# Layer 1's first edge pass: every third product for the second pass made by POOL instead of DVE

## The chip, the cores and the metric

One core of one Trainium2 chip. The metric is the device time of one execution in microseconds, median of several runs.

## The reference

Two graph layers run one behind the other, each on the normalised and rectified output so far, and each is added to it. Layer 0 is attention over 10,000 edges between 625 nodes, then a feed-forward net. Layer 1, where the change is, computes for each edge a message from the source node's row and a filter W of the edge, and sums the messages by target node:

```python
sj = xs[idx_j]; vj = xv[idx_j]
o0a = sj * Y0
o0b = jnp.einsum('efi,ei->ef', vj, Yv) / np.sqrt(3.0)
ova = sj[:, :, None] * Yv[:, None, :]
ovb = vj * Y0
m_s = s2 * W[:, :2 * F]
m_v = (v2.reshape(e, 2 * F, 3) * W[:, 2 * F:4 * F, None]).reshape(e, 6 * F)
agg = jax.ops.segment_sum(x_ij, idx_i, num_segments=n)
```

A node has 128 scalars (`xs`) and 128 vectors of three components (`xv`). `ovb` times its filter is three products of 128 columns for each edge, one for each component. Two of them are what the change is about.

## The kernel before, in words

The program is written by hand: five instruction streams (SyncE's queue SP, POOL, ScalarE = ACT, DVE, PE) that meet at counting semaphores. `S("name")` is one of them, and `wait_ge(S("name"), n)` holds an engine until it has reached n. No scheduler moves anything.

Layer 1's edges are sorted by target and cut into 84 chunks (`CH`) of 128 edges, one edge a partition. A slot row holds an edge's target, source, direction and filter; a chunk's 128 slot rows lie in `w_buf(c)`, in 32 homes (`WR`) used in turn, loaded by SP (L534). The homes are in many tensors (WO, HN, H0, BIG, WP), so that rows of one line in the profile have different names. POOL gathers the source nodes' rows by index from DRAM, `x_table`, into `xg[:, c % XR]` (L649): six homes (`XR`), each with a scalar and three vector components of 128 columns. Two gathers share one semaphore, `x_in0` to `x_in2`, and the wait of an even chunk is for both: it starts only when its own gather and that of the odd chunk behind it have landed.

**The first pass**, c from 0 to 83, makes the messages in `M`, three homes of seven blocks. For a chunk, DVE in this order:

- L1294, two products of the scalar with filters (count `t_done`); waits for the gather, and for PE to be done with chunk c-3
- L1297, second term of the dot product with the direction (ACT has made the first, L832, count `dot_a`)
- L1283, `keep_vectors(c - 1)`: the product of components two and three of chunk c-1 with their filter, 2 x 128 columns, into `vector_kept(c - 1)`. It counts `read_done`. It is the last reader on DVE of the chunk's source rows and of its filter rows
- L1302, third term of the dot product; it waits for L1297
- L1274, the one-hot of the targets, in even chunks (ACT makes the odd ones, L837 and L842)
- L1307, two more products, which waits for L1302 (count `m_done`)

ACT makes the first term for chunk c+1 (L832, which waits until PE is done with chunk c-2), and three scalings for chunk c (L854). PE multiplies the one-hot with `M` and adds up by node in PSUM: L1616, 512 columns, waits for L854; L1619, 256 columns, waits for L1307 and counts `agg1_mm`.

`read_done` frees two things. POOL starts gather c only when `read_done` has reached c-5, so when chunk c-6's product is made (the sixth home is then free). SP loads slot rows c when it has reached c-31.

**The second pass** has no gathers: PE multiplies a one-hot of DVE's with `vector_kept(c)` (L1629), which lies in PART2 (BIG), ARENA or MAXIMA for early chunks, and in the chunk's own filter rows for the last 32. Between the passes ACT and DVE copy sums out of PSUM over `xg` and `M` (`agg1`).

Of the kernel before, what the change touches and what calls it, by code (L numbers as in the profile page):

```python
# [5 lines left out]
def gnn_two_layer_kernel(nc: bass.Bass, A: dict, out: bass.AP, debug=False):  # L6
# [4 lines left out]
    ALU = mybir.AluOpType  # L11
# [4 lines left out]
    P = 128  # L16
# [5 lines left out]
    C = A["L1_gnn_W_in2f_s"].shape[0]  # L22
# [14 lines left out]
    CH0, CH = CHS  # L37
# [15 lines left out]
    WR = 32  # L53
    XR = 6
# [20 lines left out]
    with ctx:  # L75
# [105 lines left out]
        xg = carve(XR * 4 * C).rearrange("p (w j f) -> p w j f", w=XR, j=4)  # L181
# [42 lines left out]
        head_half = sb("head_half", [P, 2, 2, H], BF16)  # L224
# [74 lines left out]
        def S(name):  # L299
            if name not in sems:  # L300
                sems[name] = ctx.enter_context(nc.semaphore(name))
            return sems[name]
# [77 lines left out]
        def w_landed(c):  # L380

            return S(f"w_in{c % WR // 8}"), 16 * len([n for n in range(CH) if n // WR <= c // WR and n % WR // 8 == c % WR // 8])

        def w_part(c):

            return w_buf(c)[:, W1:SW]

        def unit(c, i):

            return w_buf(c)[:, 3 + i:4 + i]  # L390
# [16 lines left out]
        def x_landed(c):  # L407

            return S(f"x_in{c % XR // 2}"), 32 * (c // XR + 1)

        def vector_kept(c):

            return (kept[c] if c + WR < CH else w_part(c)[:, 0:2 * C]).rearrange("p (i f) -> p i f", i=2)
# [21 lines left out]
        def _(sp):  # L435
# [41 lines left out]
            for u in range(SU):  # L477
                t, a = u // 2, u % 2
                n = min(NH, N - a * NH)
# [16 lines left out]
            for q in range(QUADS0):  # L496
                for n in range(q * KT * W1_PIECES // QUADS0, (q + 1) * KT * W1_PIECES // QUADS0):
                    k, at = n // W1_PIECES, slice(n % W1_PIECES * D, (n % W1_PIECES + 1) * D)
# [30 lines left out]
            sp.wait_ge(S("w1_mm"), FT)  # L529
            for c in range(CH):  # L530
                if c >= WR:
                    sp.wait_ge(S("read_done"), c - WR + 1)
                    sp.wait_ge(S("agg1_mm"), c - WR + 1)
                sp.dma_start(w_buf(c), slots_dram[1][c * P:(c + 1) * P, :]).then_inc(S(f"w_in{c % WR // 8}"), 16)  # L534
            sp.dma_start(keys[:, :], slots_dram[1][0:CH * P, 0:1].rearrange("(c p) w -> p (c w)", p=P),
# [9 lines left out]
        def _(pool):  # L545
# [8 lines left out]
            for k in range(2):  # L554
                ins = pool.iota(pos_all[:, k, :], pattern=[[P - EP, EC]], base=SLOTS_END[k], channel_multiplier=1)
# [15 lines left out]
            for z in range(2):  # L571
                ins = pool.iota(iota_m[:, z:CH0:2], pattern=[[1 - 2 * z, PAIRS]], base=z * (CH0 - 1), channel_multiplier=0,
                                allow_small_or_imprecise_dtypes=True)
# [15 lines left out]
            for i in range(2):  # L589
                for z in range(2):  # L590
                    a = 64 * i + 32 * z
# [9 lines left out]
            for c in range(EC):  # L601
                pool.indirect_dma_start(  # L602
                    out=slots_dram[0][:, :], out_offset=bass.IndirectOffsetOnAxis(ap=pos_all[:, 0, c:c + 1], axis=0),
# [6 lines left out]
            for c in range(CH0):  # L610
                k = c // 4
# [9 lines left out]
            for c in range(CH0):  # L621
                if c == VR:
# [6 lines left out]
                    for n in range(PADS):  # L629
                        pool.indirect_dma_start(  # L630
                            out=slots_dram[1][:, :], out_offset=bass.IndirectOffsetOnAxis(ap=pad_pos[:, n:n + 1], axis=0),
# [6 lines left out]
            for c in range(EC):  # L638
                pool.wait_ge(S("biased"), c + 1)
                pool.indirect_dma_start(  # L640
                    out=slots_dram[1][:, :], out_offset=bass.IndirectOffsetOnAxis(ap=pos_all[:, 1, c:c + 1], axis=0),
                    in_=stage(c), in_offset=None).then_inc(scattered(c)[0], 16)

            pool.wait_ge(S("st_x"), 16 * TILE_PIECES)
            for c in range(CH):
                pool.wait_ge(*w_landed(c))
                if c >= XR:
                    pool.wait_ge(S("read_done"), c - XR + 1)
                pool.indirect_dma_start(  # L649
                    out=xg[:, c % XR, :, :].rearrange("p j f -> p (j f)"), out_offset=None, in_=x_table[:, :],  # L650
                    in_offset=bass.IndirectOffsetOnAxis(ap=w_buf(c)[:, 1:2].bitcast(I32), axis=0)
                ).then_inc(S(f"x_in{c % XR // 2}"), 16)


        @block.scalar
        def _(act):
# [70 lines left out]

            act.wait_ge(S("rsq_done"), 1)  # L730
            act.activation(rnorm[:, 0, :], rnorm[:, 0, :], ACT.Sqrt).then_inc(S("rnorm_done"), 1)

            for n, b in enumerate(QK_ORDER):
# [3 lines left out]
                               scale=float(D) ** -0.5 if b < KT else 1.0).then_inc(S("qk_sb"), 1)  # L737

            act.wait_ge(S("edge_consts"), 1)
            act.wait_ge(S("head_half"), 1)  # L740
            for i in range(2):
                for z in range(2):
                    ins = act.activation(pick[:, i, :, z * P // 2:(z + 1) * P // 2],
                                         head_half[:, i, z, :].unsqueeze(2).to_broadcast([P, H, P // 2]), ACT.Copy)
# [42 lines left out]
            for n, (what, t) in enumerate(WO_STEPS):  # L787
# [5 lines left out]
                if what == "att":  # L793
                    ins = act.activation(dst, block_t, ACT.Copy)  # L794
                else:
                    for k in range(KT):
                        ins = act.activation(dst[:, k, :], block_t[:, k, :], ACT.Identity,  # L797
                                             scale=lnp[:, 2, k:k + 1], bias=lnp[:, 3, k:k + 1])
# [48 lines left out]
            for c in range(CH):  # L847
# [5 lines left out]
                for i in range(3):  # L853
                    ins = act.activation(M[:, c % 3, 1 + i, :], M[:, c % 3, 6, :], ACT.Copy, scale=unit(c, i))  # L854
# [2 lines left out]
                    one_hot(c + 2, distance)  # L857

            act.wait_ge(S("agg1_closed"), 1)
            for t in range(0, NT, 4):  # L860
                n = min(2, NT - t)
                act.activation(agg1[:, t:t + n, C_OB:C_OB + 2, :],
                               PS[:, 5 + t // 2, 0:2 * C * n].rearrange("p (t m f) -> p t m f", t=n, m=2), ACT.Copy
                               ).then_inc(S("agg1_half"), 1)
# [4 lines left out]
            for t in range(0, NT, 4):  # L869
                n = min(2, NT - t)  # L870
# [17 lines left out]
        def _(dve):  # L888
# [129 lines left out]
            dve.wait_ge(S("ld_r"), 16 * EDGE_PIECES)  # L1018
            link(dve.tensor_tensor(out=rsq, in0=raw_r, in1=raw_r, op=ALU.mult))
            link(dve.tensor_reduce(out=rnorm[:, 0, :], in_=rsq, axis=X_AXIS, op=ALU.add))  # L1020
            dve.sem_inc(S("rsq_done"), 1)

            dve.wait_ge(S("edge_consts"), 1)
            for i in range(2):
                for z in range(2):
                    ins = dve.tensor_scalar(head_half[:, i, z, :], head_of[:, :], half_col(i, z), None, ALU.mult)
            ins.then_inc(S("head_half"), 1)

            bucket(1)
            chunk_tiles(0)  # L1030
# [55 lines left out]
            for z in range(2):  # L1086
                rows = slice(z * P // 2, (z + 1) * P // 2)
                first = tilef[rows, 0, z:CH0:2]
                for w in range(2):
# [3 lines left out]
                                           op=ALU.not_equal))  # L1093
# [182 lines left out]
            def filters(c):  # L1276

                return w_part(c).rearrange("p (b f a) -> p a b f", b=2, a=2)

            def keep_vectors(c):  # L1280

                dve.wait_ge(S("m_done"), c + 1)
                dve.tensor_tensor(out=vector_kept(c), in0=xg[:, c % XR, 2:4, :],  # L1283
                                  in1=filters(c)[:, 1, 1:2, :].to_broadcast([P, 2, C]), op=ALU.mult).then_inc(S("read_done"), 1)

            for c in range(CH):
                W = filters(c)
# [16 lines left out]
                if c % 2 == 0:  # L1304
# [3 lines left out]

            keep_vectors(CH - 1)
            dve.wait_ge(S("agg1_closed"), 1)  # L1310
            dve.tensor_copy(out=agg1[:, 2:4, C_OB:C_OB + 2, :], in_=PS[:, 6, :].rearrange("p (t m f) -> p t m f", t=2, m=2)
                            ).then_inc(S("agg1_half"), 1)
            dve.wait_ge(S("keyed"), 16)
# [38 lines left out]
        def _(pe):  # L1352
# [253 lines left out]
            def scatter_half(tile):  # L1606

                return PS[:, 5:8, :].rearrange("p b n -> p (b n)")[:, ds(tile * (2 * C), 2 * C)]
# [15 lines left out]
            for c in range(CH):  # L1624
                if c % 4 == 0:
                    load_tiles(c, 4, 1)
                tile = turn_tiles[c % 4]
                pe.wait_ge(S("oh3_done"), CH // 2 + c + 1)
                pe.matmul(scatter_half(tile), O[:, c % 4, :], vector_kept(c).rearrange("p i f -> p (i f)"),  # L1629
                          start=False, stop=False).then_inc(S("agg2_mm"), 1)  # L1630
            open_close(range(5, 8), False).then_inc(S("agg1_closed"), 1)
# [16 lines left out]
            for i in range(3):  # L1648
                b = VB[i]
# [33 lines left out]
```

## Time and profile before

| | |
|---|---|
| Time, median of 3 runs | 825.03 us (825.0 to 827.23) |
| The profiled execution | 825.53 us, span 823.8 us |
| Granted TensorE clock, mean | 0.966 |
| Busy: PE, DVE, POOL, ACT | 688.9, 558.5, 454.0, 326.2 us |
| Chain that ended last, by engine | PE 57%, DVE 12%, ACT 9%, DMA 8%, issue 7%, POOL 7% |

The shares of busy time are averages over all stages. The first edge pass of layer 1 begins with DVE's first product at 604.8 us and ends with PE's last sum at 756.4. "Releaser" is what the profile takes to have ended an idle time; "issue" means that it shows none. Starts of DVE operations that follow each other lie closer than their durations, since the next is taken up before the last has ended.

### The profile page before, as it was taken

What the parts mean: (1) busy time and instruction counts of PE and PEld (TensorE: products, weight loads), DVE (VectorE), ACT (ScalarE), POOL (GpSimd) and SP (SyncE); (2) the same over time, 40 slices, a digit from 0 to 9 for tenths busy, and PEclk for the clock granted to TensorE, in tenths of its full rate; (3) what the DMA queues carried; (4) which work ended last, traced back from release to release, by engine and by line L of the source; (5) the groups of instructions that cost most, each with busy time, mean ns of one, the idle gap of its engine ahead of it and who ended that gap; (6) DMA issues with size and microseconds to landing.
All of it is one profiled execution on the core that took longest, in us unless ns stands there. A gap on an engine that the chain in (4) does not pass through costs nothing.

```text
span 823.8 us, 9988 instructions
## 1 busy us (share of the span) xinstructions
PE 688.9 (84%) x2801; PEld 397.6 (48%) x2807; DVE 558.5 (68%) x1508; ACT 326.2 (40%) x789; POOL 454.0 (55%) x480
## 2 busy tenths in 40 slices
PE   0199889499999969999896999999758878788996
PEld 0166444255555525555444776454423333344885
DVE  6943744677887578898679540634269989998654
ACT  0123754377877640000042111000057878786021
POOL 6777770777777537777645771642055566561000
PEclk9999999699999989999997999999979999999999
DMA  8300883365557979766677995734968989952001
GB/s 262 117 5 5 338 292 126 92 178 176 170 173 247 376 249 395 242 180 189 220 273 257 324 366 201 239 147 137 378 191 286 309 275 307 178 156 59 1 1 63
DMA packets 87304, 168.44 MB, mean 204 GB/s; under 512 B 26028, under 2 KB 29542, under 8 KB 86000
## 3 DMA queue, kind: packets, MB, share of 16 engines
q1 hardware_dynamic: 57504, 96.69, 34.9%
q0 software_dynamic: 26096, 69.23, 26.5%
q10 hardware_dynamic: 3650, 1.87, 0.8%
q8 instruction: 25, 0.41, 0.2%
q14 instruction: 29, 0.24, 0.1%
HBM read 106.68 MB, written 61.07 MB: 204 GB/s over the span
## 4 chain that ended last, share of the span: by engine, by line
PE 57%; DVE 12%; ACT 9%; DMA 8%; issue 7%; POOL 7%; ACTq 0%; DVEq 0%; POOLq 0%; SPq 0%
PE PS L1564 9%; PE PS L1586 8%; PE PS L1528 7%; PE PS L1380 6%; PE PS L1629 4%; PE PS L1411 4%; POOL ARENA L649 4%; DMA ARENA<-x_table,BIG 3%; PE PS L1436 2%; PE PS L1616 2%; PE PS L1377 2%; PE PS L1462 1%; PE PS L1459 1%; ACT ARENA L854 1%; DMA ARENA<-x_table,WO 1%
## 5 line engine op out<-in xcount | busy, mean ns | idle before, releaser
L1616 PE MATMUL PS<-ARENA,O 128*128 128x512 f32 x168 | 94.8, 647 | 33.0 <-ACT ARENA L854 33.0
L614 POOL DMA_INDIRECT logit<-s_table,gidx x88 | 84.5, 960 | 44.0 <-issue 26.5
L1528 PE MATMUL PS<-ARENA,O 128*128 128x512 f32 x176 | 96.4, 640 | 2.2 <-DVE ARENA L1195 2.2
L602 POOL DMA_INDIRECT slots_dram<-BIG,pos x80 | 78.6, 983 | 28.6 <-issue 24.1
L1380 PE MATMUL PS<-wf,WO 128*125 128x512 f32 x160 | 83.5, 624 | 7.7 <-ACT WP L715 3.3
L1564 PE MATMUL PS<-BIG 128*128 128x320 f32 x256 | 72.0, 446 | 1.6 <-ACT BIG L797 1.6
L1126 DVE TENSOR_REDUCE MAXIMA<-PS 128x8 f32<-128x1024 f32 x44 | 53.7, 1223 | 27.0 <-PE PS L1462 25.4
L649 POOL DMA_INDIRECT ARENA<-x_table,BIG x49 | 54.5, 1112 | 30.5 <-issue 25.4
L1586 PE MATMUL PS<-BIG,ARENA 128*128 128x512 f32 x160 | 70.3, 593 | 0.9 <-ACT ARENA L806 0.9
L1564 PEld LDWEIGHTS PS<-BIG 128*128 128x128 f32 x256 | 50.2, 197 | 23.3 <-ACT BIG L797 2.0
L635 POOL DMA_INDIRECT ARENA<-v_table,gidx x48 | 50.0, 1041 | 14.6 <-issue 11.9
L1530 PEld LDWEIGHTS PS<-logit,O 128*128 128x128 f32 x176 | 33.7, 191 | 42.6 <-issue 42.6
L1616 PEld LDWEIGHTS PS<-ARENA,O 128*128 128x128 f32 x168 | 25.6, 191 | 58.3 <-issue 58.1
L1619 PEld LDWEIGHTS PS<-ARENA,O 128*128 128x128 f32 x168 | 32.5, 194 | 41.3 <-issue 41.3
L1619 PE MATMUL PS<-ARENA,O 128*128 128x256 f32 x168 | 50.7, 383 | 0.0
L854 ACT ACTIVATE ARENA<-ARENA,BIG 128x128 f32<-128x128 f32 x147 | 47.5, 386 | 0.0
L1586 PEld LDWEIGHTS PS<-BIG,ARENA 128*128 128x128 f32 x160 | 29.7, 190 | 35.4 <-issue 34.0
L794 ACT ACTIVATE BIG<-PS 128x512 f32<-128x512 f32 x5 | 2.9, 602 | 110.4 <-PE PS L1550 110.4
L1380 PEld LDWEIGHTS PS<-wf,WO 128*125 128x125 f32 x160 | 25.3, 189 | 26.2 <-issue 6.1
L715 ACT ACTIVATE WP<-PS,rcut 125x512 f32<-125x512 f32 x41 | 28.4, 692 | 21.4 <-PE PS L1380 19.8
L806 ACT ACTIVATE ARENA<-PS,cols 128x640 f32<-128x640 f32 x16 | 12.7, 794 | 58.9 <-PE PS L1564 58.9
L1411 PE MATMUL PS<-BIG 128*128 128x320 f32 x128 | 35.0, 434 | 1.1 <-ACT BIG L685 1.1
(338 smaller groups left out, 1536.4 us busy)
## 6 DMA issues: line engine op xcount, KB each, us to landing
BIG<-slots_dram SPq DMA_DIRECT2D x49, 259.0 KB, 4.6
w_table<-WP SPq DMA_DIRECT2D x41, 256.0 KB, 2.6
w_table<-BIG SPq DMA_DIRECT2D x39, 256.0 KB, 2.8
BIG<-in_L_gnn_W_dram SPq DMA_DIRECT2D x16, 256.0 KB
ARENA<-w_table SPq DMA_DIRECT2D x16, 256.0 KB, 3.6
s_table<-ARENA SPq DMA_DIRECT2D x3, 1280.0 KB
WP<-w_table SPq DMA_DIRECT2D x15, 256.0 KB, 5.5
s_table<-ARENA SPq DMA_DIRECT2D x3, 1220.0 KB
```

The lines of the kernel that those rows point to most:

```text
L602: pool.indirect_dma_start(out=slots_dram[0][:, :], out_offset=bass.IndirectOffsetOnAxis(ap=pos_all[:, 0, c:c + 1], axis=0), in_=packs[0][: ...
L614: pool.indirect_dma_start(out=logit[:, c, :], out_offset=None, in_=s_table[:, :], in_offset=bass.IndirectOffsetOnAxis(ap=gidx[:, 2, c:c + ...
L649: pool.indirect_dma_start(out=xg[:, c % XR, :, :].rearrange("p j f -> p (j f)"), out_offset=None, in_=x_table[:, :], in_offset=bass.Indire ...
L854: ins = act.activation(M[:, c % 3, 1 + i, :], M[:, c % 3, 6, :], ACT.Copy, scale=unit(c, i))
L1126: dve.tensor_reduce(out=cmax[:, :, c], in_=pair(2 * (c % 2)).rearrange("p (h n) -> p h n", h=H), axis=X_AXIS, op=ALU.max).then_inc(S("max_ ...
L1380: ins = pe.matmul(bank[0:EP, :], hid[g % 2][:, j * EP:(j + 1) * EP], wf2[:, :], start=True, stop=True)
L1411: ins = pe.matmul(PS[:, QK_BANKS[n % 3] + a, 0:NH], wqkv[:, k, b * P:(b + 1) * P], ht[:, k, a * NH:(a + 1) * NH], start=(k == 0), stop=(k ...
L1528: pe.matmul(PS[:, ds(tile, 1), :].rearrange("p a n -> p (a n)"), O[:, m, :], msgs[:, m, :], start=False, stop=False)
L1564: ins = pe.matmul(PS[:, 4 + 2 * (f % 2) + a, 0:NH], w1[:, k, f * P:(f + 1) * P], ht[:, k, a * NH:(a + 1) * NH], start=(k == 0), stop=(k == ...
L1586: ins = pe.matmul(PS[:, t, :], gelu_t[:, f, t * P:(t + 1) * P], w2[:, f, :], start=(f == 0), stop=(f == FT - 1))
L1616: pe.matmul(scatter_bank(tile), O[:, c % 4, :], M[:, c % 3, 0:4, :].rearrange("p m f -> p (m f)"), start=False, stop=False)
L1619: pe.matmul(scatter_half(tile), O[:, c % 4, :], M[:, c % 3, 4:6, :].rearrange("p m f -> p (m f)"), start=False, stop=False).then_inc(S("ag ...
```

## The change

In chunks 1, 4, 7, ... 82 (`by_pool`), 28 of 84, POOL makes the product of L1283, with the same operands, and DVE leaves it out. POOL counts `pool_read`, DVE goes on counting `read_done`, now for the others alone. `vectors_read(c)` gives the count that says that chunk c's product is made, and SP, POOL and PE use it. POOL's order is fixed: the product of chunk c-6 stands directly ahead of gather c, and for the last ones behind all gathers. The copies of PSUM sums over `xg` wait for all of POOL's products. To have a semaphore free, `rsq_done` and `head_half` of layer 0's start become one, `rsq_half`, with counts 1 and 2.

```diff
+        def vector_filter(c):
+            return w_part(c).rearrange("p (b f a) -> p a b f", b=2, a=2)[:, 1, 1:2, :].to_broadcast([P, 2, C])
...
+        def by_pool(c):
+            return c % 3 == 1
+        POOL_KEEPS = len([c for c in range(CH) if by_pool(c)])
+        def vectors_read(c):
+            n = len([k for k in range(c + 1) if by_pool(k)])
+            return (S("pool_read"), n) if by_pool(c) else (S("read_done"), c + 1 - n)
...
                 if c >= WR:
-                    sp.wait_ge(S("read_done"), c - WR + 1)
+                    sp.wait_ge(*vectors_read(c - WR))
                     sp.wait_ge(S("agg1_mm"), c - WR + 1)
...
+            def keep_vectors(c):
+                pool.wait_ge(S("m_done"), c + 1)
+                pool.tensor_tensor(out=vector_kept(c), in0=xg[:, c % XR, 2:4, :], in1=vector_filter(c), op=ALU.mult
+                                   ).then_inc(S("pool_read"), 1)
             for c in range(CH):
                 pool.wait_ge(*w_landed(c))
+                if c >= XR and by_pool(c - XR):
+                    keep_vectors(c - XR)
                 if c >= XR:
-                    pool.wait_ge(S("read_done"), c - XR + 1)
+                    pool.wait_ge(*vectors_read(c - XR))
                 pool.indirect_dma_start(
...
+            for c in range(CH - XR, CH):
+                if by_pool(c):
+                    keep_vectors(c)
...
             act.wait_ge(S("agg1_closed"), 1)
+            act.wait_ge(S("pool_read"), POOL_KEEPS)
...
             def keep_vectors(c):
+                if by_pool(c):
+                    return
                 dve.wait_ge(S("m_done"), c + 1)
...
             dve.wait_ge(S("agg1_closed"), 1)
+            dve.wait_ge(S("pool_read"), POOL_KEEPS)
...
                 pe.wait_ge(S("oh3_done"), CH // 2 + c + 1)
+                if by_pool(c):
+                    pe.wait_ge(*vectors_read(c))
                 pe.matmul(scatter_half(tile), O[:, c % 4, :], vector_kept(c).rearrange("p i f -> p (i f)"),
```

POOL in the first pass, gathers 3 to 27. Before:

```order
L649 DMA ARENA<-x_table,HN 128x512 [waits w_in0] x3
L649 DMA ARENA<-x_table,HN 128x512 [waits read_done,w_in0]
L649 DMA ARENA<-x_table,H0 128x512 [waits read_done,w_in0]
L649 DMA ARENA<-x_table,H0 128x512 [waits read_done,w_in1] x3
L649 DMA ARENA<-x_table,BIG 128x512 [waits read_done,w_in1] x5
L649 DMA ARENA<-x_table,BIG 128x512 [waits read_done,w_in2] x8
```

The same place in the changed kernel, gathers 6 to 13 (L662 is the product, L672 the gather):

```order
L672 DMA ARENA<-x_table,HN 128x512 [waits read_done,w_in0]
L662 TENSOR_TENSOR BIG<-ARENA,WO 128x256 [waits m_done,w_in0]
L672 DMA ARENA<-x_table,H0 128x512 [waits pool_read]
L672 DMA ARENA<-x_table,H0 128x512 [waits read_done,w_in1] x2
L662 TENSOR_TENSOR BIG<-ARENA,HN 128x256 [waits m_done,w_in1]
L672 DMA ARENA<-x_table,H0 128x512 [waits pool_read]
L672 DMA ARENA<-x_table,BIG 128x512 [waits read_done,w_in1] x2
```

Every third gather has a product ahead of it and waits for that product; the filter wait has moved ahead of the product.

DVE, chunk 2, in the changed kernel, from its first product on (L1323, L1326, L1331, L1301 and L1336 are the former L1294, L1297, L1302, L1274 and L1307):

```order
L1323 TENSOR_TENSOR ARENA<-WO,ARENA 128x2x128 [waits x_in1]
L1326 SCALAR_TENSOR_TENSOR ARENA<-ARENA,WO 128x128 [waits dot_a]
L1331 SCALAR_TENSOR_TENSOR ARENA<-ARENA,WO 128x128 [waits dot]
L1301 TENSOR_SCALAR O<-iota_n,WO 128x128
L1336 TENSOR_TENSOR ARENA<-WO,ARENA 128x256 [waits dot]
```

Between the two sums the product is gone, and the second now stands right behind the one that it waits for.

PE at the start of the second pass, in the changed kernel (ISA is the wait instruction):

```order
L1661 ISA [waits oh3_done]
L1661 MATMUL PS<-BIG,O 128x256
L1661 ISA [waits pool_read,oh3_done]
L1661 MATMUL PS<-BIG,O 128x256
L1661 ISA [waits oh3_done]
```

The wait for POOL's product has joined the one that was there; no instruction is added.

## Rows read from the trace of the kernel before

**Rows 1.** Busy time by stretch: L1283 (then PEclk, DMA share, GB/s); last: all engines, PE first
```profile
611.00:656.00 45.00, 10.44 (x25) 0.99 0.89 293
656.00:711.00 55.00, 12.52 (x30) 1.00 0.95 271
711.00:756.40 45.40, 10.87 (x26) 1.00 0.47 134
...
761.70:797.00 35.30, 35.20 (x162) 30.54 (x163) 22.28 (x79) 0.00 (x0) 0.00 (x0) 1.00 0.00 1
```

**Rows 2.** DVE in order of time: start, us, what
```profile
640.40 0.42 DVE L1307 TENSOR_TENSOR ARENA<-BIG,ARENA 128x256 f32<-128x256 f32 x1
640.74 0.42 DVE L1294 TENSOR_TENSOR ARENA<-BIG,ARENA 128x256 f32<-128x256 f32 x1
641.08 0.34 DVE L1297 SCALAR_TENSOR_TENSOR ARENA<-ARENA,BIG 128x128 f32<-128x128 f32 x1
641.34 0.42 DVE L1283 TENSOR_TENSOR BIG<-ARENA,BIG 128x256 f32<-128x256 f32 x1
641.68 0.34 DVE L1302 SCALAR_TENSOR_TENSOR ARENA<-ARENA,BIG 128x128 f32<-128x128 f32 x1
...
642.47 0.42 DVE L1294 TENSOR_TENSOR ARENA<-BIG,ARENA 128x256 f32<-128x256 f32 x1
```

**Rows 3.** POOL in order of time: start, us, what, idle before and releaser
```profile
635.90 1.04 POOL L649 DMA_INDIRECT ARENA<-x_table,BIG  x1 [0.68 <-issue]
...
640.87 1.11 POOL L649 DMA_INDIRECT ARENA<-x_table,BIG  x1 [0.55 <-issue]
642.66 1.04 POOL L649 DMA_INDIRECT ARENA<-x_table,BIG  x1 [0.69 <-issue]
644.25 1.11 POOL L649 DMA_INDIRECT ARENA<-x_table,BIG  x1 [0.55 <-issue]
```

**Rows 4.** DVE in order of time, behind a late gather
```profile
627.10 0.42 DVE L1294 TENSOR_TENSOR ARENA<-BIG,ARENA 128x256 f32<-128x256 f32 x1 [1.38 <-DMA ARENA<-x_table,BIG]
```

**Rows 5.** Chain of waits in the calm stretch: start, us, what
```profile
720.17 0.40 ACT ARENA L832
...
721.88 1.12 PE PS L1616 x2
723.00 0.45 PE PS L1619 x2
...
723.54 0.40 ACT ARENA L832
```

**Rows 6.** DMA issues, 655 to 711 us, then 711 to 750: count, median us to landing
```profile
ARENA<-x_table,BIG POOLq DMA_INDIRECT x20, 5.0
...
ARENA<-x_table,BIG POOLq DMA_INDIRECT x9, 3.6
```

**Rows 7.** DVE in order of time, first chunk
```profile
605.20 0.35 DVE L1297 SCALAR_TENSOR_TENSOR ARENA<-ARENA,WO 128x128 f32<-128x128 f32 x1
605.59 0.35 DVE L1302 SCALAR_TENSOR_TENSOR ARENA<-ARENA,WO 128x128 f32<-128x128 f32 x1
```

**Rows 8.** POOL's groups by line: count, busy us, mean ns, idle before
```profile
L626 POOL MEMSET WP<- 128x518 f32 x1 | 0.5, 532 | 17.9 <-DMA w_table<-WP 17.9
...
L565 POOL TENSOR_SCALAR_AFFINE_SELECT tri<-tri 128x128 f32<-128x128 f32 x1 | 0.3, 294 | 0.1
...
L564 POOL MEMSET tri<- 128x128 f32 x1 | 0.2, 205 | 0.0
```

**Rows 9.** Early in the kernel, in order of time: POOL, then DVE
```profile
29.55 1.81 POOL L602 DMA_INDIRECT slots_dram<-BIG,pos  x1 [0.30 <-issue]
...
28.83 1.71 DVE L1014 TENSOR_SCALAR H<-H 128x2560 f32<-128x2560 f32 x1
```

**Rows 10.** POOL in order of time: a scatter behind an operation it waits for, and the next
```profile
300.71 1.01 POOL L630 DMA_INDIRECT slots_dram<-WP,pad_pos  x1 [0.64 <-POOL WP L627]
302.03 0.98 POOL L630 DMA_INDIRECT slots_dram<-WP,pad_pos  x1 [0.31 <-issue]
```

More of the change, by code:

```diff
@@ L726, in _ @@
             evac_ht(KT, "t1_ps", "ht1", KT, lambda k: dict(scale=lnp[:, 0, k:k + 1], bias=lnp[:, 1, k:k + 1]))
-            act.wait_ge(S("rsq_done"), 1)
+            act.wait_ge(S("rsq_half"), 1)
             act.activation(rnorm[:, 0, :], rnorm[:, 0, :], ACT.Sqrt).then_inc(S("rnorm_done"), 1)
@@ L739, in _ @@
             act.wait_ge(S("edge_consts"), 1)
-            act.wait_ge(S("head_half"), 1)
+            act.wait_ge(S("rsq_half"), 2)
             for i in range(2):
@@ L1020, in _ @@
             link(dve.tensor_reduce(out=rnorm[:, 0, :], in_=rsq, axis=X_AXIS, op=ALU.add))
-            dve.sem_inc(S("rsq_done"), 1)
+            dve.sem_inc(S("rsq_half"), 1)
             dve.wait_ge(S("edge_consts"), 1)
@@ L1026, in _ @@
                     ins = dve.tensor_scalar(head_half[:, i, z, :], head_of[:, :], half_col(i, z), None, ALU.mult)
-            ins.then_inc(S("head_half"), 1)
+            ins.then_inc(S("rsq_half"), 1)
             bucket(1)
@@ L1280, in keep_vectors @@
             def keep_vectors(c):
+                if by_pool(c):
+                    return
                 dve.wait_ge(S("m_done"), c + 1)
-                dve.tensor_tensor(out=vector_kept(c), in0=xg[:, c % XR, 2:4, :],
-                                  in1=filters(c)[:, 1, 1:2, :].to_broadcast([P, 2, C]), op=ALU.mult).then_inc(S("read_done"), 1)
+                dve.tensor_tensor(out=vector_kept(c), in0=xg[:, c % XR, 2:4, :], in1=vector_filter(c), op=ALU.mult
+                                  ).then_inc(S("read_done"), 1)
             for c in range(CH):
```

## The prediction

> **What bounds the kernel now.** I read the busy time by stretch first, then DVE and POOL in order of time, then the chain of waits. Layer 1's first edge pass runs from 604.8 to 756.4 us, 84 chunks; only it is touched in length, since the second pass is full of matmuls (35.20 us busy of 35.30 [rows 1]). DVE makes 25 chunks in 45 us, then 30 in 55, then 26 in 45.4: 1.80, 1.83 and 1.75 us a chunk, at DMA shares of 0.89, 0.95 and 0.47 [rows 1]. Between waits DVE runs back to back: an even chunk starts at 640.74 and the odd one at 642.47, 1.73 us later [rows 2]; two chunks together take 3.38 us, read from POOL's gathers, which DVE releases (640.87 to 644.25 [rows 3]). So the undisturbed pace is 1.69. Against it the first stretch lost 45 - 25 x 1.69 = 2.7 us and the second 55 - 30 x 1.69 = 4.3. Those 7.0 us are late gathers: DVE stood 1.38 us for one at 627.10 [rows 4].
>
> A second limit lies right beside DVE. In the calm stretch the chain of waits does not run through DVE but round ACT and PE: L832 at 720.17, the three L854, L1616 at 721.88, L1619 at 723.00, and L832 two chunks on at 723.54 [rows 5]. That is 3.37 us for two chunks, and the product of L1283 is not in this loop.
>
> Third, the gathers. An even chunk waits for its own gather and the odd one after it (they share a semaphore). The odd gather 21 starts at 635.90 and chunk 20 at 640.74 [rows 2, 3]: it has 4.84 us. The median to landing is 5.0 us in the loaded stretch and 3.6 in the calm one [rows 6]. Odd gathers that meet no wait must land inside 4.84, so the slack under load lies between 0 and, say, 0.6 us; I take 0.3. In the calm stretch it is about 1.2.
>
> **What the change takes from DVE.** 28 of 84 products leave DVE. L1283 lasts 0.42 us, but it fills a gap: the two sums L1297 and L1302 start 0.60 us apart with it (641.08, 641.68 [rows 2]) and 0.39 without it, in chunk 0, where there is none (605.20, 605.59 [rows 7]). The relief is 0.21 us a product, 28 x 0.21 = 5.9 us in all. I count it as 0.4: the loop of ACT and PE takes 3.37 where DVE takes 3.38 [rows 3, 5], 42 pairs x 0.01.
>
> **What it puts on POOL.** Nothing in the trace is a two-input POOL operation. POOL writes 518 columns in 532 ns, 128 in 205, and reads and writes 128 in 294 [rows 8]. A column written costs (532 - 205) / 390 = 0.84 ns, one input 89 ns for 128. For 256 columns: 205 + 128 x 0.84 = 0.31 us for the write, twice 0.18 for the inputs, 0.67 us. The low bound is the write alone, 0.31. The high bound takes DVE's interference: the POOL gather beside a DVE operation of 1.71 us took 1.81 us, where 1.01 is usual [rows 9, 10]; 0.67 x 1.8 = 1.2 us. I take 0.67, nearest to the like operation with one input.
>
> By the Trainium skill (GPSIMD Engine Reference, section 3.1 on elementwise work) POOL takes 4497 ns for 2048 float32 columns of two inputs, and an estimate from that is 0.56 us for 256 before any start-up; with it the delay below would be 0.1 us smaller at each product.
>
> Where it lands on POOL decides. The product of chunk 19 is free to start when L1307 ends, 640.40 + 0.42 = 640.82, but gather 24 is then running, from 640.87 to 641.98 [rows 2, 3]. So it runs from about 642.03 to 642.70. Gather 25 waits for it to be complete; behind a POOL operation that it waits for, a gather starts 0.64 us later, against 0.3 otherwise [rows 10]. It starts at 643.34 instead of 642.66, **0.68 us late**. The next starts at 643.34 + 1.11 + 0.30 = 644.75 instead of 644.25, 0.50 late, and the third at 646.16, where 642.66 + 3.38 = 646.04 would be on time.
>
> In six chunks there are two products. One is in front of an odd gather: 0.68 late, less 0.3 slack, 0.38 us of standstill. The other is in front of an even gather, which costs nothing by itself, and the odd one behind it is 0.50 late: 0.20. Nothing gives it back, as all engines of the ring stand then. Per six chunks 0.58 us. Chunks 8 to 62 lie in the two loaded stretches, nine turns of six: 5.2 us. In the calm stretch the slack covers both, and only POOL's own sum remains: three gathers of 1.11, two gaps of 0.30, 0.64, the product and 0.05 make 5.29 us where three chunks take 5.07 [rows 3, 10]. With the 1.01 of a gather that follows another at once it would be 4.99 and cost nothing [rows 10]; I keep the 1.11 measured in this pass, and count 0.2 us for each of the last seven turns of three, 1.4. Sum: 5.2 + 1.4 - 0.4 = **6.2 us slower**.
>
> **Edits at no cost.** SP now waits on two counts before it loads a filter row again, 32 chunks behind, so neither is late. PE's second pass waits on POOL's count in the same wait instruction as on the one-hot, as the rows of its order show, and the products are long made. The copies behind the pass wait for POOL's last product, of chunk 82, free to start a chunk before the pass ends; if POOL were late by more than about 3 us the cover would be gone. Ahead of each product stands the filter wait that stood ahead of the gather. The renamed semaphore of ScalarE counts the same two events.
>
> The base is the profiled execution, 825.53 us, 0.5 above the median of 825.03: 825.5 + 6.2 = **831.7 us**.
>
> **Rivals.** (a) *POOL stops DVE* (0.28). If DVE and POOL exclude each other while the product reads, DVE stands for it 28 times. For: the gather stretched to 1.81 us beside DVE's operation of 1.71 [rows 9]. Against: that DVE operation has one input, and the ones here have two; nothing shows DVE being held by POOL. Price: 28 x (0.67 - 0.21) = 12.9, of which the 7.0 us of waits for gathers take about 2 along, since the ring gains time as DVE stands: 11, so 836.5 us. The Trainium skill (SBUF — State Buffer, the section on its two separate sides) says that a DVE instruction with two SBUF inputs and a POOL instruction that reads SBUF lock each other out for a whole instruction; by that rule this rival is what happens, and the trace agrees only for the side on which POOL waits.
>
> (b) *Hidden* (0.22). The product takes under 0.4 us, or odd gathers have 0.6 us of slack: no standstill, and ACT's loop holds the pace. Also here: the change does not do what it says, because POOL's products come so early or late that counts hide them. 825.5 us. Against: DVE had to wait for gathers under load already [rows 4].
>
> (c) *Faster* (0.12). DVE's relief gets through, because ACT and PE only follow DVE and close up when it is shorter. It decides if L832 starts earlier once DVE does and POOL's product stays under 0.35 us; then 28 x 0.21 = 5.9 come off: 819.6 us. Against: the loop of [rows 5] has no DVE step in it, and the bound of the product would have to be near its lowest.
>
> **How the numbers follow.** My forecast, POOL late in front of gathers, has 0.38, with its own range of 827 to 836. What a measurement can tell from no change is 0.3%, 2.5 us. Slower by more: forecast without its lower edge and (a), 0.64. Same: (b) and that edge, 0.24. Faster: (c), 0.12. With the product at 1.2 us POOL needs 5.82 us for three chunks of 5.07, 28 x 0.75 = 21, less the 7.0 already lost: +14, 839.5. The range goes from 823, which leaves most of (c) out, to 841, which takes in that bound and (a): 0.15 outside.
>
> **What would show it.** Right: POOL products of 0.6 to 0.8 us that follow a gather at once; the gather behind 0.5 to 0.9 us later against its chunk than now; more DVE idle at L1294 put down to x_table gathers, some 12 us where there are 7, most of it before 711 us; L1297 and L1302 0.39 apart behind a chunk of POOL's; DVE operations no longer than now. (a) would show DVE operations stretched, or gaps as long as the product beside it, and 1.9 us a chunk in the calm stretch too. (b) would show 1.69 everywhere and the same waits. (c) would show pairs under 3.3 us. I am wrong if POOL's product is outside 0.4 to 1.0 us, or if the calm stretch changes as much as the loaded one.

## The result and the profile after

The changed kernel takes 840.45 us (median of 4 runs, 837.2 to 841.5) against 825.14 us in the runs of the kernel before taken beside it: ratio 1.017, 95% interval 1.014 to 1.020. It is **15.3 us slower**. The profiled execution took 841.49 us with a span of 839.7. The sign and the range held; the size did not, 15.3 where 6.2 was forecast.

Lines have moved: L1294 is L1323 now, L1297 L1326, L1283 L1312, L1302 L1331, L1274 L1301, L1307 L1336; POOL's product is L662 and its gather L672.

From the page: busy time of each engine, share of the span and instructions, then the chain that ended last by engine.

```profile
PE 693.8 (83%) x2807; PEld 398.7 (47%) x2807; DVE 575.6 (69%) x1480; ACT 327.8 (39%) x789; POOL 481.4 (57%) x508
...
PE 53%; DVE 20%; DMA 7%; ACT 7%; issue 6%; POOL 5%; ACTq 0%; DVEq 0%; POOLq 0%; SPq 0%
```

28 operations left DVE, and yet its busy time rose by 17.1, from 558.5. Added up line by line over the pass, the operations that both kernels have got 24.6 us longer: L1331 takes 40.5 us where L1302 took 28.9, L1336 40.4 where L1307 took 35.3, the one-hots 18.1 where they took 11.7. DVE's share of the chain rose from 12% to 20%.

Stretches of the pass, busy time of DVE's first product (L1323) and its count, which is the count of chunks:

```profile
612.90:656.00 43.10, 9.15 (x22) 1.00 0.86 272
656.00:725.00 69.00, 14.21 (x34) 0.98 0.88 247
725.00:772.80 47.80, 10.01 (x24) 1.00 0.37 113
```

43.10/22, 69.00/34 and 47.80/24 give 1.96, 2.03 and 1.99 us a chunk, where [rows 1] gave 1.80, 1.83 and 1.75 (one chunk more or less in a window moves these by 0.06 to 0.09). **The calm stretch, at a DMA share of 0.37, lost as much as the loaded ones.** The granted clock is 0.98 to 1.00, so it is not TensorE's clock. From DVE's first product of chunk 0 to that of chunk 83 it is 162.2 us (606.63 to 768.88), 147.7 before: 14.5 us of the 15.3 lie between them.

DVE in order of time: start, us, what. Chunks whose product POOL makes (645.00, 650.85) and one whose product DVE makes (648.78):

```profile
645.00 0.35 DVE L1326 SCALAR_TENSOR_TENSOR ARENA<-ARENA,BIG 128x128 f32<-128x128 f32 x1
645.38 0.81 DVE L1331 SCALAR_TENSOR_TENSOR ARENA<-ARENA,BIG 128x128 f32<-128x128 f32 x1
646.12 0.76 DVE L1301 TENSOR_SCALAR O<-iota_n,BIG 128x128 f32<-128x128 f32 x1
646.80 0.41 DVE L1336 TENSOR_TENSOR ARENA<-BIG,ARENA 128x256 f32<-128x256 f32 x1
647.13 0.41 DVE L1323 TENSOR_TENSOR ARENA<-BIG,ARENA 128x256 f32<-128x256 f32 x1
...
648.78 0.42 DVE L1323 TENSOR_TENSOR ARENA<-BIG,ARENA 128x256 f32<-128x256 f32 x1
...
650.51 0.42 DVE L1323 TENSOR_TENSOR ARENA<-BIG,ARENA 128x256 f32<-128x256 f32 x1
650.85 0.34 DVE L1326 SCALAR_TENSOR_TENSOR ARENA<-ARENA,BIG 128x128 f32<-128x128 f32 x1
651.22 0.81 DVE L1331 SCALAR_TENSOR_TENSOR ARENA<-ARENA,BIG 128x128 f32<-128x128 f32 x1
652.07 0.84 DVE L1336 TENSOR_TENSOR ARENA<-BIG,ARENA 128x256 f32<-128x256 f32 x1
652.83 0.41 DVE L1323 TENSOR_TENSOR ARENA<-BIG,ARENA 128x256 f32<-128x256 f32 x1
```

POOL at the first of these places: start, us, what, idle before and releaser.

```profile
644.79 1.11 POOL L672 DMA_INDIRECT ARENA<-x_table,BIG  x1 [0.53 <-DVE ARENA L1336]
645.92 0.86 POOL L662 TENSOR_TENSOR BIG<-ARENA,BIG 128x256 f32<-128x256 f32 x1
647.32 1.08 POOL L672 DMA_INDIRECT ARENA<-x_table,BIG  x1 [0.53 <-POOL BIG L662]
```

At the product of 645.92 two DVE operations are long: L1331 takes 0.81 instead of 0.34 and L1301 0.76 instead of 0.28. At the next product they are L1331 and L1336 (0.84 instead of 0.42). Each is 0.42 to 0.48 us too long, 0.9 to 0.95 per product. What comes next, L1323, has its old length again. From 647.13 to 648.78 and to 650.51 the chunks take 1.65 and 1.73 us as ever; the one with POOL's product runs from 650.51 to 652.83, 2.32 us. Three chunks take 5.70 here, 5.85 in the turns between, against 3 x 1.69 = 5.07. Per product the ring of engines that wait for each other loses 0.63 to 0.78 net. L1331 got long before the product is shown to start: it begins at 645.38 and would have ended at 645.72, 0.2 us ahead of 645.92.

The product itself lasts 0.86 us (median), not 0.67, and the gather behind it starts 0.53 us later here, 0.27 in others.

DVE's waits from 612 to 773 us: what waited for what, us in total, times, longest:

```profile
DVE ARENA L1323 <- DMA ARENA<-x_table,BIG: 1.5, 1, 1.5
DVE ARENA L1323 <- PE PS L1649: 0.5, 1, 0.5
```

The same view of the pass before has 4.9 us of waits for x_table gathers, five of them. The waits that I expected to grow have nearly gone.

### The profile page after: what moved, and what is told of

The parts are those of the page before. It is cut to its first block, busy times and chain, and to the rows that moved or that the text cites. A ratio compares the mean times of both kernels' runs of the same rounds, so it can differ in the third digit from the quotient of the medians.

```text
span 839.7 us, 10024 instructions
## 1 busy us (share of the span) xinstructions
PE 693.8 (83%) x2807; PEld 398.7 (47%) x2807; DVE 575.6 (69%) x1480; ACT 327.8 (39%) x789; POOL 481.4 (57%) x508
## 4 chain that ended last, share of the span: by engine, by line
PE 53%; DVE 20%; DMA 7%; ACT 7%; issue 6%; POOL 5%; ACTq 0%; DVEq 0%; POOLq 0%; SPq 0%
PE PS L1594 9%; PE PS L1616 8%; PE PS L1558 7%; PE PS L1410 6%; PE PS L1661 4%; PE PS L1441 4%; DMA ARENA<-x_table,BIG 3%; PE PS L1407 2%; PE PS L1466 2%; DVE ARENA L1331 2%; DVE ARENA L1323 2%; DMA s_table<-ARENA 2%; DVE ARENA L1326 2%; PE PS L1492 1%; PE PS L1489 1%
## 5 line engine op out<-in xcount | busy, mean ns | idle before, releaser
L629 POOL DMA_INDIRECT logit<-s_table,gidx x88 | 86.2, 980 | 43.9 <-issue 26.5
L672 POOL DMA_INDIRECT ARENA<-x_table,BIG x49 | 55.0, 1123 | 24.9 <-issue 11.1
```

Source lines behind the costliest of these rows:

```text
L629: pool.indirect_dma_start(out=logit[:, c, :], out_offset=None, in_=s_table[:, :], in_offset=bass.IndirectOffsetOnAxis(ap=gidx[:, 2, c:c + ...
L672: pool.indirect_dma_start(out=xg[:, c % XR, :, :].rearrange("p j f -> p (j f)"), out_offset=None, in_=x_table[:, :], in_offset=bass.Indire ...
```

## The experiments

Theory E: DVE stands while POOL's product holds it up (rival (a) of the prediction). Theory A: POOL is late in front of gathers (the forecast). Every ratio is to the kernel before, run on the same chip, with its 95% interval.

### The product left out

```diff
-                pool.tensor_tensor(out=vector_kept(c), in0=xg[:, c % XR, 2:4, :], in1=vector_filter(c), op=ALU.mult
-                                   ).then_inc(S("pool_read"), 1)
+                pool.sem_inc(S("pool_read"), 1)
```

> The changed kernel with POOL's 28 products left out: POOL only counts them, so the second pass uses stale columns there, and neither engine makes them. It prices DVE's relief alone. Theory A (the loop of ACT and PE of 3.37 us for two chunks caps the pace, as the prediction had it): within 1.5 us of before, 824 to 826. Theory B (ACT and PE only follow DVE): 28 x 0.21 = 5.9 us faster, about 819.

Measured: 824.2 us, ratio 1.000 (0.998 to 1.002). DVE is rid of 28 products, nobody makes them, and nothing is gained. The chain of waits in its calm stretch, by line:

```profile
by line: PE PS L1645 36.7%; ACT ARENA L879 33.1%; PE PS L1648 11.1%; ACT O L862 11.0%; ACT ARENA L857 10.0%; issue 6.8%; ACTq L856 0.4%
...
722.92 0.40 ACT ARENA L857
...
726.28 0.40 ACT ARENA L857
```

It goes round ACT and PE in 3.36 us for two chunks, the loop of [rows 5], with no step of DVE in it. In the changed kernel the same view from 736 to 743 us is all DVE:

```profile
by line: DVE ARENA L1331 31.1%; issue 24.2%; DVE ARENA L1323 21.5%; DVE ARENA L1336 12.8%; DVE ARENA L1326 11.4%; DVE WO L1312 9.6%; DVE O L1301 2.0%
```

So the whole loss comes from POOL's product being there, and the relief is worth nothing.

### POOL busy as long, with writes only

```diff
-                pool.tensor_tensor(out=vector_kept(c), in0=xg[:, c % XR, 2:4, :], in1=vector_filter(c), op=ALU.mult
-                                   ).then_inc(S("pool_read"), 1)
+                pool.memset(SLOTS[:, 0:910] if c < 80 else vector_kept(c), 0.0).then_inc(S("pool_read"), 1)
```

> The changed kernel with each POOL product replaced by a POOL write of 910 columns (about 0.86 us, the product's measured length) to unused memory, the product left out. POOL is as busy and its gathers are as late, but nothing is read by POOL. Theory 'late gathers' (the prediction's): as slow as the changed kernel, 838 to 842. Theory 'exclusion' (DVE stands while POOL reads SBUF): DVE's operations keep 0.34 and 0.42 us, and what is left is the cost of late gathers alone, 826 to 832.

Measured: 830.6 us, ratio 1.006 (1.004 to 1.008), +4.9 us. The product is left out. The memset lasts 0.88 us, as long as the product, and the gathers behind it are as late; DVE's waits for gathers, and its operations beside a memset that runs from 732.86 to 733.73:

```profile
DVE ARENA L1322 <- DMA ARENA<-x_table,BIG: 8.2, 9, 1.8
```

```profile
732.08 0.35 DVE L1330 SCALAR_TENSOR_TENSOR ARENA<-ARENA,HN 128x128 f32<-128x128 f32 x1
732.35 1.48 DVE L1300 TENSOR_SCALAR O<-iota_n,HN 128x128 f32<-128x128 f32 x1
732.54 1.28 DVE L1335 TENSOR_TENSOR ARENA<-HN,ARENA 128x256 f32<-128x256 f32 x1
732.88 0.95 DVE L1322 TENSOR_TENSOR ARENA<-HN,ARENA 128x256 f32<-128x256 f32 x1
...
733.88 0.42 DVE L1311 TENSOR_TENSOR HN<-ARENA,HN 128x256 f32<-128x256 f32 x1
```

With those listed under the names WP and HN (1.0 and 0.6) the waits come to 9.8 us where the kernel before has 4.9: **a late POOL costs about 4.9 us** (3 to 7 by the interval), where the forecast had 5.2 for it. What is held here is the one-hot L1300, in 13 chunks: it has one input, and takes 0.56 us in the mean, 0.28 before. The two-input operations keep their length elsewhere; here the ones taken up behind the held one-hot are shown long because they end with it, at 733.83. They started in time, and L1311 behind them starts some 0.4 us late, not 1.2. So this run is not wholly free of standstill; the next pair tells how much of the 4.9 is late gathers.

### The same with a semaphore for each gather home

Gathers of an even and an odd chunk share a semaphore. Here each home of x rows has its own (layer 0's, by then out of use), so an even chunk no longer waits for the odd gather.

```diff
-            return S(f"x_in{c % XR // 2}"), 32 * (c // XR + 1)
+            return S(f"v_in{c % XR}"), 32 * (CH0 // VR) + 16 * (c // XR + 1)
...
-                ).then_inc(S(f"x_in{c % XR // 2}"), 16)
+                ).then_inc(S(f"v_in{c % XR}"), 16)
```

In the kernel before:

> The kernel before with a semaphore of its own for each of the six gather homes, so that an even chunk no longer waits for the odd chunk's gather. Theory 'odd gathers leave no slack' (the prediction's 7.0 us of standstill in the pass, with 4.84 us between an odd gather and the even chunk): up to 5 us faster, about 820.5. Theory 'the standstills come from something else' (DMA load, filter rows): within 1.5 us of before.

Measured: 821.7 us, ratio 0.993 (0.989 to 0.996), **3.9 us faster by the medians, 6.1 by the ratio, and the fastest version that computes everything**. DVE's waits for gathers in the pass fall from 4.9 to 1.6 us.

With the memset in place of the product:

> The kernel of e2 (POOL writes of 0.87 us in place of its products, nothing made, 5 us slower than before) with a semaphore of its own for each gather home. If e2's loss is late odd gathers, it goes: 820 to 826. If it is POOL being full, or the one-hots that POOL's writes hold, it stays: 829 to 831.

Measured: 820.7 us, ratio 0.993 (0.990 to 0.995). POOL is late by as much as in the run before, the one-hots are held as there, and it costs nothing against the 0.993 without any memset. So the +4.9 needs the shared semaphore: it is late odd gathers. The held one-hots cost nothing that shows in the time; with 28 products gone DVE has 0.42 us to spare in six chunks, about what one held one-hot takes.

In the changed kernel:

> The changed kernel with a semaphore of its own for each gather home, as in e8. Late gathers cost nothing then (e10), so what is left is DVE's standstill beside POOL's products: 28 x (0.95 - 0.21) = 20.7 us on top of e8's 821.7 if it is all paid, 838 to 843, hardly faster than the changed kernel. If late gathers were the larger part of the changed kernel's loss: 826 to 832.

Measured: 835.6 us, ratio 1.012 (1.007 to 1.017), 2.4 us below the range that I had put down. DVE waits 0.3 us for gathers in the whole pass. Against 0.993 for the same edit without the product that is 2.0%, 16 us: with late gathers out of the question the loss stands in full. Theory A is out as the main cause.

### What the two engines do to each other

A small kernel without the rest. DVE makes five operations of each kind, on 128 x 256 float32, first alone, then beside 28 POOL products, then beside 28 POOL copies (one input), then beside 28 memsets. At the end 36 DVE products run beside six pairs of gather and POOL product, beside six triples of gather, one-column memset that is waited for, and product, and beside six gathers alone. POOL's memsets are short and end at 54.35 us, so DVE's operations with an input in PSUM, which start at 55.45 in that round, and the ones behind them, say nothing of memsets.

> A kernel that leaves the whole computation out and measures by itself: DVE runs five each of two-input products, scalar_tensor_tensor, tensor_scalar (SBUF, and from PSUM), two-input with one from PSUM, and reduce, all of 256 columns, alone, then beside back-to-back POOL products, POOL one-input copies and POOL writes; then two-input products beside gathers with a product right behind, with a waited-for memset between, and beside gathers alone. Exclusion of DVE's second SBUF read: two-input SBUF operations and tensor_scalar from SBUF take 0.4 us longer or more beside products, those with at most one SBUF input that is no fast copy keep their length, and beside POOL writes the two-input ones keep theirs. General interference: all kinds are stretched alike. Early start: two DVE operations stretched for each product behind a gather, one with the memset between.

DVE's groups in order of time, us for all in a group; the row at 50.81 us with x1 is the first operation of the group below it:

```profile
2.60 1.76 DVE L88 TENSOR_TENSOR OD<-A,B 128x256 f32<-128x256 f32 x5
...
6.26 1.40 DVE L94 TENSOR_SCALAR OD<-A,col 128x256 f32<-128x256 f32 x5
...
9.54 1.74 DVE L100 TENSOR_TENSOR OD<-PS,B 128x256 f32<-128x256 f32 x5
...
13.05 3.87 DVE L88 TENSOR_TENSOR OD<-A,B 128x256 f32<-128x256 f32 x5
...
21.16 3.73 DVE L94 TENSOR_SCALAR OD<-A,col 128x256 f32<-128x256 f32 x5
...
26.77 1.73 DVE L100 TENSOR_TENSOR OD<-PS,B 128x256 f32<-128x256 f32 x5
...
47.14 1.76 DVE L88 TENSOR_TENSOR OD<-A,B 128x256 f32<-128x256 f32 x5 [0.18 <-DVE OD L103]
...
50.81 3.68 DVE L94 TENSOR_SCALAR OD<-A,col 128x256 f32<-128x256 f32 x1
50.81 4.72 DVE L94 TENSOR_SCALAR OD<-A,col 128x256 f32<-128x256 f32 x5
...
60.95 18.70 DVE L88 TENSOR_TENSOR OD<-A,B 128x256 f32<-128x256 f32 x36 [0.17 <-DVE OD L103]
79.83 15.34 DVE L88 TENSOR_TENSOR OD<-A,B 128x256 f32<-128x256 f32 x36 [0.18 <-DVE OD L88]
96.38 12.16 DVE L88 TENSOR_TENSOR OD<-A,B 128x256 f32<-128x256 f32 x36 [1.21 <-POOLq L77]
```

Two inputs from SBUF: 1.76 us alone and beside memsets, 3.87 beside products (2.56 beside copies). The same with one input from PSUM: 1.73 beside products, not touched. One input from SBUF with a per-partition number, the form of the one-hots: 1.40 alone, 3.73 beside products, 0.81 each. Beside memsets the five take 4.72, but that is one operation: the first stands from 50.81 until POOL's row of memsets has run out, 3.68 us, and the other four take 0.33 to 0.34 each. So what collides is the kind of access, not POOL being busy. The Trainium skill (SBUF — State Buffer, the section on its two separate sides) says just this: a DVE operation with two SBUF inputs and a POOL operation that reads SBUF shut each other out, and one that only writes does not. This trace agrees, with 3.87 against 1.76.

The last three groups measure the size. 36 products take 12.16 us beside bare gathers, 0.338 each, so gathers don't hold DVE. (18.70 - 12.16) / 6 is **1.09 us of standstill for each product directly behind a gather**; with the small memset and its wait between, (15.34 - 12.16) / 6 = **0.53**. So twice as much is lost where the product stands right behind the gather: there two DVE products are shown long for each one of POOL's (0.98 and 0.94 us), and one (0.94) with the memset between.

The changed kernel shows both cases too. All but two of its products follow a gather at once, and nearly all of these hold two DVE operations. The product at 763.66 finds POOL idle and holds one, by 0.48 us (the one at 769.04 does the same). POOL, then DVE:

```profile
763.66 0.85 POOL L662 TENSOR_TENSOR BIG<-ARENA,BIG 128x256 f32<-128x256 f32 x1 [0.57 <-DVE ARENA L1336]
```

```profile
763.83 0.83 DVE L1326 SCALAR_TENSOR_TENSOR ARENA<-ARENA,BIG 128x128 f32<-128x128 f32 x1
764.70 0.35 DVE L1331 SCALAR_TENSOR_TENSOR ARENA<-ARENA,BIG 128x128 f32<-128x128 f32 x1
```

### The small memset in the changed kernel

```diff
                 pool.wait_ge(S("m_done"), c + 1)
+                link(pool.memset(pad_pos[:, 0:1], 0))
                 pool.tensor_tensor(out=vector_kept(c), in0=xg[:, c % XR, 2:4, :], in1=vector_filter(c), op=ALU.mult
```

> The changed kernel with a one-column POOL memset, and a wait for it, between the gather and each product. In the changed kernel two DVE operations are stretched by 0.47 us each where the product follows a gather at once, and only one where it stands alone at the end of the pass. Theory 'early start' (those parts of POOL that do not work on the gather begin the product before the gather has ended, and hold DVE from then): only one DVE operation is stretched, 28 x 0.47 = 13 us less standstill, less what gathers later by 0.3 us cost: 828 to 833. Theory 'the product is two holds' (it stops DVE twice, wherever it stands): no gain, 840 to 845.

Measured: 833.5 us, ratio 1.010 (1.006 to 1.014), 0.5 above the range for the early start and far from that for two holds. POOL has more to do, and the kernel is 6 us faster than the changed one (1.017 less 1.010). Net of the relief one product then costs 0.53 - 0.21 = 0.32 us, 28 of them 9.0, and the waits for gathers are back at 4.9 us, as in the kernel before: +9.0 by this working, 8.2 measured (0.0099 x 825). That the second half of the standstill belongs to the place right behind a gather is shown. How it arises inside POOL (whether the waiting instruction already claims what DVE needs) is not; nor do these runs separate the memset from the wait for it.

### Half the columns, half the products

One component of the product only, 128 columns instead of 256; the other component is missing in the second pass:

```diff
-                pool.tensor_tensor(out=vector_kept(c), in0=xg[:, c % XR, 2:4, :], in1=vector_filter(c), op=ALU.mult
+                pool.tensor_tensor(out=vector_kept(c)[:, 0:1, :], in0=xg[:, c % XR, 2:3, :], in1=vector_filter(c)[:, 0:1, :], op=ALU.mult
```

> The changed kernel with POOL's product cut to one component, 128 columns; the other component of these 28 chunks is left out of the output. Standstill in proportion to the columns: about 0.5 us a product instead of 0.95, and gathers less late: 828 to 832. Standstill by the number of holds (one for the gather's end, one for the product): 835 to 840.

Measured: 829.6 us, ratio 1.005 (1.001 to 1.008). The product lasts 0.50 us. Again two DVE operations are long, but by 0.20 and 0.31:

```profile
741.76 0.54 DVE L1331 SCALAR_TENSOR_TENSOR ARENA<-ARENA,H 128x128 f32<-128x128 f32 x1
742.33 0.73 DVE L1336 TENSOR_TENSOR ARENA<-H,ARENA 128x256 f32<-128x256 f32 x1
```

The standstill, 0.5 us where the full product has 0.95, goes with the columns: it is time that the product needs, not a fixed cost of switching. Six undisturbed chunks take 10.68 us in this profile (744.72 to 755.39 us), 11.55 with the full product and 10.14 in the kernel before. By that the half products cost 28 x 0.27 = 7.6 us; the median shows 3.9 (1 to 7), and the profiled execution was with 834.8 us the longest of ten. This difference stays open.

Every sixth chunk instead of every third, 14 products:

```diff
-            return c % 3 == 1
+            return c % 6 == 1
```

> The changed kernel with POOL's product in every sixth chunk (c % 6 == 1), 14 instead of 28. Each product by itself costs the same: half of the changed kernel's 15 us, 831 to 834. If only the crowd of them costs (POOL full): under 827.

Measured: 834.9 us, ratio 1.010 (1.006 to 1.013), 8 us: half the products, about half the loss. The median is 0.9 above the expected range.

### Is the relief really capped by ACT and PE?

Four homes instead of three for the rows that ACT and DVE hand to PE, and six one-hots instead of four, so that ACT may run a chunk further ahead of PE:

```diff
...
-                if c >= 3:
-                    act.wait_ge(S("agg1_mm"), c - 2)
-                act.activation(M[:, c % 3, 4, :], xg[:, c % XR, 1, :], ACT.Copy, scale=unit(c, 0)).then_inc(S("dot_a"), 1)
+                if c >= 4:
+                    act.wait_ge(S("agg1_mm"), c - 3)
+                act.activation(M[:, c % 4, 4, :], xg[:, c % XR, 1, :], ACT.Copy, scale=unit(c, 0)).then_inc(S("dot_a"), 1)
...
```

In the kernel before, and then with POOL's product left out as in the first experiment:

> The kernel before with four homes for a chunk's messages instead of three, and six one-hots instead of four, which takes the loop of ACT and PE (3.37 us for two chunks) away. DVE alone takes 3.38 us for two, so by the theory of two equal limits it is within 1 us of before.

> e1 (28 products made by nobody, left out of the output) with the four homes of e11. e1 was no faster than before. If that was the loop of ACT and PE, DVE's relief now shows: up to 28 x 0.21 = 5.9 us faster than before, 819 to 821. If DVE's 0.21 us is lost in another way (ACT itself full at 1.66 us a chunk, late gathers), within 1.5 us of before.

Measured: 827.3 us, ratio 1.002 (1.000 to 1.004), and 822.2 us, ratio 0.996 (0.994 to 0.999). Opening one limit alone gives nothing, as opening the other alone gave nothing. Both together give 3.0 us (0.0036 x 825), and 4.7 against the kernel with four homes (1.0021 - 0.9964), of the 5.9 us of relief; 822.2 lies between the two ranges that were expected. The chain from 722 to 728 us then runs through DVE:

```profile
by line: DVE ARENA L1322 25.1%; DVE ARENA L1330 19.3%; DVE ARENA L1325 17.8%; DVE ARENA L1335 15.2%; issue 12.9%; DVE HN L1311 11.2%; DVE O L1300 2.3%
```

In the calm stretch the whole relief arrives: six chunks take 9.73 us (735.49 to 745.22), 10.14 in the kernel before (740.60 to 750.74) and 10.09 in the first experiment (739.80 to 749.89), and 0.42 is what two products are worth. So there are two limits beside each other, and the relief comes through only where both are opened. Whether over the whole pass it is 3 us or nearly all of 5.9 these intervals (0.2% either way) don't tell.

## Why the prediction was right in sign and wrong in mechanism and size

The kernel got slower, as forecast, but not by the mechanism that the forecast had as the main one. That the sign came right is luck as far as that mechanism goes.

**The relief** (5.9 us, counted as 0.4): right. Left out altogether, the products are worth 0.0 +- 0.24%, and the loop that I gave as the reason is the one in the chain.

**Late odd gathers** (5.2 us): the mechanism is real and its size would have been right, 4.9 us with a POOL busy as long and writing only, and nothing with a semaphore for each home. That 5.2 and 4.9 agree so well is in part luck: the 0.3 us of slack in it was a choice between two bounds, and the product was taken as 0.67 us where the memset lasts 0.88. But in the changed kernel it hardly appears: as DVE stands for each product, the ring turns in 1.95 us a chunk instead of 1.78 (162.2 and 147.7 over 83), the window of an odd gather widens, and waits fall to 1.5 us. I forecast "some 12 us where there are 7"; they were 4.9 by the view of waits (the 7.0 against the undisturbed pace held other things too), and became fewer.

**POOL's own sum in the calm stretch** (1.4 us): gone with it. With the ring slower, POOL has time; what slows that stretch is DVE.

**The size of the product** (0.67 us, bounds 0.31 to 1.2): it lasts 0.86. The 0.67 is right for a product by itself. In the small kernel products follow each other every 0.68 us, and are shown 0.72 us long, once DVE has only operations that they don't collide with; beside two-input ones it is every 0.86 us, each shown 0.90 us long.

```profile
14.88 0.90 POOL L47 TENSOR_TENSOR OP<-PA,PB 128x256 f32<-128x256 f32 x1
...
30.89 0.72 POOL L47 TENSOR_TENSOR OP<-PA,PB 128x256 f32<-128x256 f32 x1
```

So the 0.2 us that the sum lacked are the same collision, from POOL's side. The gap to the gather behind it (0.64) was 0.27 or 0.53. Together 1.13 to 1.39, where 1.31 was forecast, so this step did no harm.

**The step that failed** is a term that the sum 5.2 + 1.4 - 0.4 does not have: DVE's standstill beside the product. I put it at nothing in the forecast with the words "nothing shows DVE being held by POOL", and gave *POOL stops DVE* 0.28 and my forecast 0.38. No row of the pass before could have shown it, since POOL only issues gathers there; the absence of a row was taken as evidence. The one row I had, the scatter (I called it a gather) that lasted 1.81 us beside DVE [rows 9], fits two engines that exclude each other, seen from the other side, and the rule of the Trainium skill that I quoted spoke for it. A row for DVE's side did stand at the kernel's start, and I overlooked it. POOL reads and writes 128 columns there beside a two-input operation of DVE that takes 0.29 us as a rule (median of 15) and 0.37 here:

```profile
13.61 0.29 POOL L595 TENSOR_SCALAR_AFFINE_SELECT swap<-swap 128x128 f32<-128x128 f32 x1
13.63 0.37 DVE L932 SCALAR_TENSOR_TENSOR BIG<-BIG,offs 125x80 f32<-125x80 f32 x1
```

What the runs showed in place of the missing term: most of the 28 products hold DVE for 0.9 to 0.95 us, the last two for 0.5, and all together for 24.6 us. The two terms that the sum did have, 5.2 and 1.4, are hardly there in the changed kernel.

**The price of that rival** was low as well. It was 28 x (0.67 - 0.21) less 2 for the waits, 11 us. With the measured standstill it is 24.6 less the relief of 5.9, 18.7, less 4.9 - 1.5 = 3.4 for waits that went: 15.3, where 14.5 were measured in the pass. The relief counts in full here, since DVE is the limit while it stands. The 0.8 us between stay open. The rival assumed that DVE stands as long as the product lasts. It stands 0.53 us where something waited for is between gather and product, and about twice that where the product follows the gather at once.

Of the signs I named, "1.9 us a chunk in the calm stretch too" and "DVE operations stretched" were those of (a), and both came. The edits counted at no cost (SP's second count, PE's added wait, the renamed semaphore) cost nothing that shows: SP waits for a product in four places, 1.7 us in all, and no engine is shown waiting for a filter row.

## What to carry to other kernels

Work moved from DVE to POOL isn't moved off DVE if both read SBUF: here a product of 0.42 us, worth 0.21 in its place, took about 0.9 from DVE. Before pricing the busy time of the new home, ask which operations of the old one will run beside it, and whether the relief meets a second limit at once; where the stage has no such pair of operations, look for one in other stages, and treat a missing row as unknown and not as no. And look at semaphores that two transfers share: one for each home gave 0.7% here, by an edit of two lines.

## What the runs showed of the hardware that I had not expected

- A POOL product of 256 columns directly behind an indirect gather holds DVE 1.09 us, with a waited-for memset of 0.11 us between 0.53. DVE's operations are long already before the product's shown start.
- POOL's memsets, which leave two-input DVE operations alone (1.76 and 1.76 us for five), hold the one-input form with a per-partition number. The first such operation did not get in between memsets that followed each other every 0.25 us: it stood 3.68 us, until the last had ended. Beside a row of POOL products DVE and POOL take turns, and each such operation takes 0.81 us. The Trainium skill (SBUF — State Buffer, the section on its two separate sides) puts `tensor_scalar` among the operations that can take both ports and so collide with any POOL operation; the trace agrees.
- A DVE product with one input in PSUM (1.74 and 1.73 us), `tensor_scalar` from PSUM (2.04 and 2.04) and a reduction (1.71 and 1.71) aren't held by POOL's products at all.
